# Building the dispatch selections of the second expert layer by half groups, elsewhere in VectorE's order, with a third group on GpSimd

### What is the reference?

```python
probs = softmax(x @ Wr + br); topk_p, topk_e = top_k(probs, 2)
pos = (cumsum(one_hot(e_flat), axis=1) - one_hot)[chosen expert]     # rank of the token in its batch
keep = pos < cap                                                     # cap = 20
flat_idx = (e_flat * B + b_idx) * cap + pos
buf = zeros(E * B * cap, C).at[flat_idx].add(x_rep * keep)           # the dispatch
h = relu(buf @ W1 + b1); y = h @ W2 + b2
out = sum over the two choices of y[flat_idx] * p * keep
```

### Which lines change?

GpSimd makes groups 0 to 2, twelve batches instead of eight, one or two in each of steps 30 to 36. VectorE's `select` makes two batches of a group instead of four, and the halves stand at other places: group 3 in steps 32 and 33, group 4 in steps 35 and 36, group 5 in step 36 and after `pick` of the last call, groups 6 and 7 at the end as before. TensorE waits for two halves where it waited for a group; its order stays.

```diff
-        POOLED = 2
+        POOLED = 3
...
-                for b in {30: (0,), 31: (1,), 32: (2,), 33: (3,), 34: (4,), 35: (5,), 36: (6, 7)}.get(n, ()):
+                for b in {30: (0,), 31: (1, 2), 32: (3, 4), 33: (5, 6), 34: (7, 8), 35: (9,), 36: (10, 11)}.get(n, ()):
                     select(b)
...
-                    pe.wait_ge(L["sel"], g - POOLED + 1)
+                    pe.wait_ge(L["sel"], 2 * (g - POOLED + 1))
...
-            def select(g):
-
-                for j in range(G):
+            def select(g, part):
+
+                k = 2 * (g - POOLED) + part
+                for j in (2 * part, 2 * part + 1):
                     b = g * G + j
                     last = dve.tensor_scalar(sel[g][:, j, :], iota_row[:, :], sl[0][:, b:b + 1], None, ALU.is_equal)
                 last.then_inc(L["sel0"], 1)
-                dve.wait_ge(L["sel0"], g - POOLED + 1)
-                for j in range(G):
+                dve.wait_ge(L["sel0"], k + 1)
+                for j in (2 * part, 2 * part + 1):
...
+            GAPS = {33: (3, 1), 35: (4, 0)}
+
             def step(n):
                 maxima(n, 0)
+                if n == 36:
+                    select(4, 1)
+                    select(5, 0)
...
                     dve.bn_aggr(mva[b % 2][:, :], sta[b % 2][:, :]).then_inc(C["mv"], 1)
+                if n in GAPS:
+                    select(*GAPS[n])
                 if inside(b4):
                     dve.wait_ge(C["mv2"], b4 + 1)
                     dve.wait_ge(C["rr2"], b4 + 1)
...
                 elif n == 32:
                     late[1].pick()
+                    select(3, 0)
...
                 elif n == 34:
                     late[1].fix()
-                    select(2)
-                    select(3)
-                elif n == 35:
-                    select(4)
...
             r.first(C["lgev"], B)
-            select(5)
             r.second()
             r.pick()
+            select(5, 1)
             r.take()
...
-            select(6)
-            select(7)
+            for g in (6, 7):
+                for part in range(2):
+                    select(g, part)
```

### Where does the old version spend its time?

One profiled execution on the slowest core, in us unless ns is written; L12 is line 12 of the kernel. 1 busy time (PEld: TensorE's weight loads), 2 busy tenths in 40 slices (PEclk: granted clock), 3 DMA queues, 4 the chain that ended last, 5 costly groups with the idle time before them and its releaser, 6 DMA issues.

```text
span 806.5 us, 15778 instructions
## 1 busy us (share of the span) xinstructions
PE 705.3 (87%) x5556; PEld 518.3 (64%) x5556; DVE 503.3 (62%) x1529; ACT 402.5 (50%) x1105; POOL 409.7 (51%) x566
## 2 busy tenths in 40 slices
PE   5899998899888766499956999999999995799998
PEld 3666566565555454288843677777777773678887
DVE  4666779879887883022215578777788876823322
ACT  3778765656665313133313566666666652222232
POOL 6412123311287466800015677777777534699930
PEclk9999999999999857699985999999999997689999
DMA  9200500000011000225411111100000000214544
GB/s 196 52 13 25 195 1 1 0 2 1 5 41 39 23 20 7 60 74 146 117 50 33 27 27 28 29 20 17 12 13 12 6 2 1 78 55 122 133 104 110
DMA packets 58474, 38.21 MB, mean 47 GB/s; under 512 B 9194, under 2 KB 53924, under 8 KB 58404
## 3 DMA queue, kind: packets, MB, share of 16 engines
q1 hardware_dynamic: 52996, 31.60, 14.6%
q0 software_dynamic: 4096, 5.28, 2.4%
q10 hardware_dynamic: 1312, 0.43, 0.3%
HBM read 26.25 MB, written 14.16 MB: 50 GB/s over the span
## 4 chain that ended last, share of the span: by engine, by line
PE 63%; DVE 18%; ACT 9%; issue 4%; POOL 3%; DMA 2%; ACTq 0%; POOLq 0%; DVEq 0%
PE ps L1220 9%; PE ps L1229 9%; PE ps L1291 5%; PE ps L1270 5%; PE ps L1274 4%; PE ps L1372 3%; ACT hT L727 3%; PE ps L1295 3%; DVE mxa L1845 2%; PE ps L1047 2%; PE ps L1032 2%; PE ps L1084 2%; PE ps L1426 2%; POOL rows L505 1%; PE ps L1067 1%
## 5 line engine op out<-in xcount | busy, mean ns | idle before, releaser
L594 POOL DMA_INDIRECT yg<-res,slot_i x64 | 67.7, 1057 | 91.8 <-DMA res<-ye 75.5
L1845 DVE TENSOR_REDUCE mxa<-ps 128x8 f32<-128x960 f32 x64 | 73.7, 1152 | 43.1 <-PE ps L1274 42.9
L890 ACT ACTIVATE pT<-ps 120x1024 f32<-120x1024 f32 x64 | 65.5, 1023 | 68.1 <-PE ps L1295 68.1
L1229 PEld LDWEIGHTS ps<-w,hT 128*128 128x128 f32 x640 | 76.5, 192 | 5.1
L505 POOL DMA_INDIRECT rows<-hs,slot_i x64 | 66.1, 1033 | 22.2 <-issue 17.8
L1270 PE MATMUL ps<-kb,qT 32*128 32x480 f32 x256 | 72.3, 640 | 4.9 <-DVE mxa L1845 4.6
L1229 PE MATMUL ps<-w,hT 128*128 128x128 f32 x640 | 76.6, 275 | 0.0
L1291 PE MATMUL ps<-qT,kb 32*120 32x128 f32 x1024 | 73.6, 282 | 0.8 <-ACT nmr L907 0.8
L1291 PEld LDWEIGHTS ps<-qT,kb 32*120 32x120 f32 x1024 | 61.0, 180 | 9.1 <-ACT nmr L907 8.6
L611 POOL TENSOR_SCALAR nmh<-mk 128x480 bf16<-128x480 int32 x32 | 58.6, 1830 | 2.4
L1823 DVE TENSOR_SCALAR hT<-ps 128x320 f32<-128x320 f32 x32 | 15.7, 492 | 62.1 <-PE ps L1220 62.1
(11 more groups left out here) (270 smaller groups left out, 1838.0 us busy)
## 6 DMA issues: line engine op xcount, KB each, us to landing
res<-ye SPq DMA_DIRECT2D x16, 320.0 KB, 2.9
w<-in_L_ffn_W_dram SPq DMA_DIRECT2D x16, 256.0 KB, 3.7
c_s<-in_ctx_dram SPq DMA_DIRECT2D x12, 240.0 KB, 3.3
rows<-ye SPq DMA_DIRECT2D x8, 320.0 KB, 4.4
rowbuf<-rows SPq DMA_DIRECT2D x8, 320.0 KB, 3.9
yb<-res SPq DMA_DIRECT2D x8, 320.0 KB
xs<-in_x_dram SPq DMA_DIRECT2D x8, 256.0 KB, 7.1
w<-L_ffn_experts_inter_dram SPq DMA_DIRECT2D x8, 256.0 KB, 3.4
```

Source lines behind the costliest of these rows:

```text
L594: pool.indirect_dma_start(out=yg[v][:, k, :], out_offset=None, in_=res_d[0], in_offset=bass.IndirectOffsetOnAxis(ap=slot_i[:, k, b:b + 1], ...
L890: act.activation(pT[b % 2][0:M, 2 * half:2 * half + 2, :], ps[0:M, 2:4, :], ACT.Exp).then_inc(C["p"], 1)
L1229: last = pe.matmul(bank[6 + r // 4][:, (r % 4) * D:(r % 4 + 1) * D], hT[s][:, c, r * 128:(r + 1) * 128], w2[s][:, c, :], start=(c == 0 and ...
L1845: dve.tensor_reduce(mxa[b % 2][:, 8 * half:8 * half + 8].rearrange("p (g j) -> p g j", g=2), ps[:, 0:2, 0:HG * M].rearrange("p g (j m) -> ...
```

### What were the times without the change?

| | before |
|---|---|
| median of 3 runs | 807.77 us (807.68 to 809.83) |
| profiled execution | 808.31 us, span 806.5 us |
| PE busy / DVE busy / ACT busy / POOL busy | 705.3 / 503.3 / 402.5 / 409.7 us |
| granted TensorE clock, 680 to 690 us | 0.50 |
| granted TensorE clock, 720 to 806 us | 1.00 |

### Did it help?

The kernel after takes 799.47 us (median of 4 runs, 799.12 to 800.23), the kernel before 808.62 us beside it (4 runs, 807.68 to 809.83). The profiled execution took 799.63 us, with a span of 797.9 us. All runs of the kernel before, over three series, spread from 804.59 to 809.83 us, those of the kernel after, over two, from 799.12 to 800.23 us, and of the kernel before one execution was traced, of 808.31 us.

What follows compares the result with a forecast made beforehand. A serial chain, not an engine's throughput, was taken to bound the kernel between about 676 and 708 us. Ranks 3.5 us earlier plus a little from a shorter slow-clock stretch gave about 3.8 us: 804.0 us, range 801.6 to 806.4.

Steps and rivals of the forecast that it cites:

- a little: TensorE's clock: a shorter slow-clock stretch adds a little to the sum of about 3.8 us.
- The last layer norm: Step 34 to the last `hs`: groups 2 and 3 (4.7 us) leave VectorE; some 1.6 us is left as gain.
- The answer: Step 34: TensorE's and ScalarE's reply, partly hidden by selections, still takes about 2 us, so 2.7 us should be won.
- The lateness: Step 34: with two batches there, GpSimd reaches the next variance power about 1.2 us late.
- Asking for the ranks: Last logits to ranks: half of group 5 (2.3 us whole) moves into the wait; VectorE asks about 4.5 us earlier.
- Getting the ranks: TensorE's dispatch of groups 0 to 2: 24 matmuls from 686 us end near 693, so ranks come 3.5 us earlier.
- The strongest way to the other side: Steps 31 to 35: GpSimd's second batch delays layer norms 1 to 2 us, batch 11 the ranks; about 810 us; slower 0.06.

Runs made afterwards that it cites:

- second trace of the change: The kernel after, unaltered, run and traced once more on another chip; 799.48 us, ratio 0.9906 to the kernel before at 807.42 us.
- GpSimd's part alone: Kernel before, with GpSimd also making group 2, VectorE keeping whole groups 3, 4 and 5 at the old places; 804.79 us, ratio 0.9946.
- VectorE's part alone: Kernel after, but GpSimd keeps two groups at its old steps and VectorE makes group 2 after step 34's routing; 806.42 us, ratio 0.9976.

### Why was the prediction too cautious?

**Main cause.** Selections were taken out of the serial chain that runs from VectorE's last layer norms over the last routing to the experts, and this chain became 4.84 us shorter (36.54 to 31.70 us between the layer norm of step 32 and the last selection). TensorE then entered the experts at full clock, worth, with the last dispatch, another 2.0 us (101.97 to 99.96 us from the last selection to the end). Both were found again in a second trace of the change (31.68 and 99.92 us).

The forecast was a sum: the ranks asked for 4.5 us earlier, 1.0 us of it lost again at TensorE, and "a little", 0.3 us, for a shorter stretch at half clock, 3.8 us in all. The traces show 4.52, 0.19 and 2.01 us for these three, and two terms that the sum did not have: 0.51 us in the last selections, and 1.75 us that lie ahead of all that the change does. They add up to the 8.6 us between the two spans. Two steps failed: the clock, put at next to nothing, and the price of TensorE's matmuls ahead of the ranks. Without the 1.75 us the time would still lie just below the range (801.2 against 801.6 us).

**The last layer norm: right, and a little more.** The forecast took 4.7 us of selections out of step 34, set 2 us of TensorE's and ScalarE's answer against it, which left 2.7, and took off 1.2 us more, as GpSimd would come late to the power of the next variance; it kept 1.6 us. From the start of step 32's layer norm to the end of the last one the traces have 18.33 us before and 16.35 after, 1.98 us less. The answer shows as VectorE's wait of 1.86 us, and from the layer norm of step 34 to the next residual sum 2.65 us were won. The lateness came smaller. GpSimd began the power of step 35, the last, 0.4 us after VectorE's statistics (680.78), against 0.1 us before:

```profile
681.18 0.19 POOL L577 TENSOR_TENSOR pwb<-mvb,eps_ln 128x1 f32<-128x1 f32 x1
```

It was ready before the half of group 4 that VectorE put in front of the layer norm had ended, so this layer norm waited for nothing on GpSimd. That half cost 0.4 us there, and steps 32 to 34 lost 0.2 us.

**Asking for the ranks: right in its path, the number in part by luck.** The forecast was 4.5 us earlier in all, but the terms that it names, 1.6 us from the layer norm and 2.3 us for group 5 taken from between the last logits and the ranks, add up to 3.9 us. Behind the last layer norm 2.54 us were won (9.52 to 6.98 us), together 4.52 us, so both terms came out larger. With both halves of group 5 put back between the last logits and the ranks, this stretch was 8.34 us, and the kernel took 801.22 us; 1.1 us of its distance to the change lay ahead of step 32.

**Getting the ranks: the step that failed inside the chain.** The forecast let TensorE take 1 us back: 24 matmuls from 686 us at the half-clock price of 0.29 us (4.63 us for 16) would have ended at 693. They took 6.05 us instead of 6.9, without a gap: the granted clock was 0.50 up to 689 us and 0.90 from 689 to 690. The price came from rows at half clock and was carried over to a run in which the clock rose. The ranks' matmul was done by 690.08 us, half a microsecond after VectorE had asked for it. VectorE, busy with a half group, took the ranks 1.05 us after asking, where it had been 0.86 before. So 0.19 us was lost and not 1.0, and that by VectorE's own half group, not by TensorE.

**The last selections: not in the sum.** Groups 6 and 7 took 4.66 us in halves and 5.18 us in whole groups. This repeats in every trace, halves 4.66 to 4.67 us, whole groups 5.18 to 5.20. From the taking of the ranks to the last selection 0.5 us came off. The difference lies in group 7: it took 2.88 us whole and 2.36 in halves, group 6 took 2.30 us both ways. In whole groups GpSimd added up a selection of its own (line 642, at 703.53 us) during group 7's last test, in halves only after it (697.80). That this is the reason was not tested.

**The clock: the step that failed by most.** The forecast had "a little" from a shorter stretch at half clock. In the kernel before, TensorE idled 1.18 us ahead of the dispatch of group 6 and 1.45 us ahead of that of group 7. The granted clock was 0.94 from 700 to 705 us and 0.50 from 705 to 710. The last 8 dispatch matmuls took 2.50 us, and the first 12 of the experts 4.94 us. After the change TensorE also fell to 0.50 (from 696 to 699 us), but rose again within the uninterrupted matmuls of groups 6 and 7, and those 12 took 3.49 us at 1.00. That this is the clock's doing was shown without the change: with matmuls of no use put into these idle stretches, the kernel before ran the same work in 1.35 and 3.49 us and took 805.27 us beside 808.27. The size, 2.0 us, rests on one trace of the kernel before, whose runs spread over 5 us; at which clock the others entered the experts is not on record. The Trainium skill, page "TensorE: Matmul & The Clock Gate", section "Part 1: The HAM clock gate", says that "the default state is throttled, and activity releases the throttle"; the trace with the filled idle time agrees (1.00 where it was 0.50).

**The two parts need each other.** With GpSimd's third group alone the kernel took 804.79 us, with VectorE's order alone 806.42, beside 808.27; both together take 799.47. With GpSimd's part alone TensorE waited 2.21 us for VectorE to ask for the ranks. With VectorE's part alone the ranks stood behind GpSimd's batch 7 and 16 matmuls, and VectorE idled 2.20 us. Each part alone leaves the other engine as the last to arrive, and in the one traced execution of each the experts started at half clock (5.09 and 6.48 us for the first 12 matmuls). With VectorE's order alone that execution was the slowest of eight, which lay between 802.05 and 809.69 us.

**Ahead of the change: open.** The profiled run of the change was already 1.75 us ahead at the layer norm of step 32, and the second one 1.19 us. All of the first lead was there within 23 us of the start, in code that is the same, long before any selection. TensorE's second pair of matmuls of line 982 before:

```profile
22.24 0.97 PE L982 MATMUL ps<-cT,mT 128*128 128x480 f32 x2
```

and after:

```profile
20.36 0.97 PE L982 MATMUL ps<-cT,mT 128*128 128x480 f32 x2
```

From there to step 32's layer norm it took 645.75 us before and 645.88 after. Over seven traces this pair starts between 20.36 and 22.24 us, in the kernel before the latest, and the layer norm of step 32 between 666.24 and 669.52. In the second trace of the change the pair starts at 21.36 us. So 6.9 of the 8.6 us are shown to be the change's own. For the rest no mechanism was found; the medians of two series lie 9.15 and 7.94 us apart, so one to two microseconds beyond the 6.9 stay unexplained.

**The strongest way to the other side** was that GpSimd's doubled selections would delay each layer norm by 1 to 2 us, and its last batch the ranks. In step 34 the wait for GpSimd grew from 1.02 to 1.18 us; in steps 33 and 35 VectorE's halves covered it, and the last batch was done at 688.11 us, without a gap in TensorE's dispatch.

### What carries over to other kernels?

Work with slack belongs where its engine would wait anyway, cut small enough to end with the wait (here one half group ran 0.5 us beyond it). Before moving it, list every engine that the next link waits for, since here moving VectorE's selections alone left GpSimd's batch 7 as the last to arrive. When a chain of short waits leads into a matmul stage, price that stage at the clock with which TensorE will enter it: matmuls put into the idle time show in one run what the clock is worth.

### What did the runs show of the hardware that was not expected?

The clock at the start of the experts did not go by the length of the last waits alone. With VectorE's part alone TensorE waited 1.58, 0.93 and 1.18 us ahead of the last two dispatches and of the experts, and the first 12 matmuls took 6.48 us. With the whole change but both halves of group 5 put back ahead of the ranks it waited 1.64, 0.93 and 1.18 us, and they took 3.49. What went before those waits differs, and no run takes that apart.

VectorE and GpSimd slowed each other in some pairings on 128x160 tiles, and not in all. After the change two of VectorE's first equality tests took 0.51 us with GpSimd idle (at 689.48 us) and 0.77 us while GpSimd was making a selection (at 682.51), two of the second ones 0.68 (at 690.02) and 0.95 us (at 683.32). Beside GpSimd's gated selections, behind the last ranks, they took 0.51 and 0.68 us, as alone. There GpSimd was the one that took longer, 1.16 us beside VectorE's last selections and 0.90 us once these were done:

```profile
696.68 1.16 POOL L637 TENSOR_SCALAR rowbuf<-iota_row,sl,gate 128x160 f32<-128x160 f32 x1
...
700.56 0.90 POOL L634 TENSOR_SCALAR cm<-iota_row,sl,gate 128x160 f32<-128x160 f32 x1
```

The Trainium skill, page "GPSIMD Engine Reference", section "1. Specifications", states that GpSimd's SBUF interfaces are shared with VectorE, with contention where a VectorE instruction runs in a 2-port performance mode or has two inputs in SBUF. VectorE's second test has two such inputs; which engine pays, and how much, differed between these rows, and no run measured the sharing alone.
